# TensorE's program of a chunked delta-rule stage written as hardware loops of two tiles

### What does this kernel compute?

```python
h = _layernorm(x) * (1 + ca) + sa
q, k, v = (h @ Wq), (h @ Wk), (h @ Wv)          # heads of 16
q = _l2norm(q) / math.sqrt(D);  k = _l2norm(k)
dt = softplus(h @ Walpha + dt_bias)
alpha = exp(-exp(A_log) * dt);  beta = sigmoid(h @ Wbeta)
def step(state, inp):                            # scan over the tokens
    state = a_t[..., None, None] * state
    stored = einsum('bhij,bhj->bhi', state, k_t)
    delta = b_t[..., None] * (v_t - stored)
    state = state + einsum('bhi,bhj->bhij', delta, k_t)
    o_t = einsum('bhij,bhj->bhi', state, q_t)
out = out * rsqrt(mean(out * out) + 1e-06) * rms_w
out = out * silu(h @ Wgate) @ Wout
```

### What was edited?

TensorE's straight program over the rounds becomes a few single rounds and three hardware loops (`pe.Fori`), each with two tiles in its body, so that buffers are picked by parity; waits compare a semaphore with a register's value. The projected rows have two buffers where they had three. VectorE writes the normalized rows tile by tile to two buffers `h`, the mean and scale have two buffers, and the loads of x wait for these writes. The last decays of the groups are kept and turned after the projections, through `t1_ps` and `t2_ps`.

```diff
...
         x = [sb(f"x{i}", [P, LN, DIM]) for i in both]
+        h = [sb(f"h{i}", [P, DIM]) for i in both]
         stats = sb("stats", [P, LN, 6])
...
-        rows = [sb(f"rows{i}", [P, 4 * DIM]) for i in range(3)]
+        rows = [sb(f"rows{i}", [P, 4 * DIM]) for i in both]
...
-        last = sb("last", [P, HEADS, HEAD])
+        last = sb("last", [P, GROUPS, HEADS, HEAD])
...
+        last_ps = (t1_ps, t2_ps)
...
                 def load_x(q):
                     if q >= 2:
-                        sync.wait_ge(turned, at((q - 1) * LN))
+                        sync.wait_ge(h_ready, at((q - 1) * LN))
...
             def _(pe):
                 pe.wait_ge(consts, at(CONSTS))
 
-                def turn(n):
-
-                    if n % LN == 0:
-                        pe.wait_ge(h_ready, at(n // LN + 1))
-                    if n > 0:
-                        pe.wait_ge(hT_ready, at(n))
-                    if n > 1:
-                        pe.wait_ge(ab_copied, at(n - 1))
+                def turn(m, i):
+                    pe.wait_ge(hT_ready, at(m))
+                    pe.wait_ge(h_ready, at(m + 1))
+                    if not (isinstance(m, int) and m < 2):
+                        pe.wait_ge(ab_copied, at(m - 1))
+                    pe.sem_inc(begun, 1)
                     for k in range(HALVES):
-                        mm = pe.transpose(t1_ps[:, k * P:(k + 1) * P], x[n // LN % 2][:, n % LN, k * P:(k + 1) * P], ident[:, :])
+                        mm = pe.transpose(t1_ps[:, k * P:(k + 1) * P], h[i][:, k * P:(k + 1) * P], ident[:, :])
                     mm.then_inc(turned, 1)
...
-                def project_vk(n):
+                def project_vk(n, i):
                     pe.wait_ge(hT_ready, at(n + 1))
...
-                    if n + 1 < TILES:
+                    pe.wait_ge(rows_ready, at(n))
+                    project(i, rows_ps[:, :], slice(0, 2 * DIM), vk_done)
...
+                def project_ab(n, i, turning):
+                    if turning:
                         pe.wait_ge(hT_ready, at(n + 2))
-                    project(n, t1_ps[:, 2 * P:2 * P + AB], slice(4 * DIM, PROJ), ab_done)
-
-                def project_qg(n):
+                    project(i, t1_ps[:, 2 * P:2 * P + AB], slice(4 * DIM, PROJ), ab_done)
+
+                def project_qg(n, i):
                     pe.wait_ge(vk_copied, at(n + 1))
-                    project(n, rows_ps[:, :], slice(2 * DIM, 4 * DIM), qg_done)
...
+                def turn_rows(n, i):
                     pe.wait_ge(rows_ready, at(n + 1))
-                    if n > 0:
-                        pe.wait_ge(qkT_ready, at(n))
+                    pe.wait_ge(qkT_ready, at(n))
...
-                def multiply_pairs(n):
+                def multiply_pairs(n, i, pairs_before):
+                    if i == 0:
+                        pe.wait_ge(selected, at(pairs_before))
                     pe.wait_ge(qkT_ready, at(n + 1))
-                    if n % 2 == 0 and n > 0:
-                        pe.wait_ge(selected, at(n // 2))
+                    pe.sem_inc(begun, 1)
...
 
-                def turn_last(g, solves):
+                def turn_last(g):
                     pe.wait_ge(last_ready, at(g + 1))
-                    if solves > 0:
-                        pe.wait_ge(vw_copied, at(solves))
+                    if g >= 2:
+                        pe.wait_ge(last_copied, at(g - 1))
...
-                def solve(c, copies):
+                def solve(c, i):
+                    pe.wait_ge(vw_copied, at(c))
+                    pe.wait_ge(sides_ready, at(c + 1))
                     pe.wait_ge(blocks_ready, at(c + 1))
-                    pe.wait_ge(sides_ready, at(c + 1))
-                    if c > 0:
-                        pe.wait_ge(vw_copied, at(c))
-                    pe.wait_ge(last_copied, at(copies))
+                    pe.sem_inc(begun, 1)
...
-                turn(0)
-                copies = 0
-                for n in range(ITERATIONS):
-                    if n + 1 < TILES:
-                        turn(n + 1)
-                    if n < TILES:
-                        project_vk(n)
-                        project_ab(n)
-                    if 0 <= n - 1 < TILES:
-                        turn_rows(n - 1)
-                    if n < TILES:
-                        project_qg(n)
-                    if 0 <= n - 2 < TILES:
-                        multiply_pairs(n - 2)
-                    g, m = group_at(n)
-                    c = n - C_LAG
-                    if m == GAMMA_AT:
-                        turn_last(g, max(0, c))
-                        copies += 1
-                    if 0 <= c < TILES:
-                        solve(c, copies)
+                def step(m, i, half, turning=True, projecting=True, turning_rows=True, pairing=True, solving=True):
+                    if turning:
+                        turn(m, i)
+                    if projecting:
+                        project_vk(m - 1, 1 - i)
+                        project_ab(m - 1, 1 - i, turning)
+                    if turning_rows:
+                        turn_rows(m - 2, i)
+                    if projecting:
+                        project_qg(m - 1, 1 - i)
+                    if pairing:
+                        multiply_pairs(m - 3, 1 - i, half - 1)
+                    if solving:
+                        solve(m - SOLVE_AT, 1 - i)
+
+                def single(m, **parts):
+                    step(m, m % 2, m // 2, **parts)
+
+                def twos(first, end, **parts):
+                    with pe.Fori(first // 2, end // 2) as half:
+                        for i in range(2):
+                            step(half * 2 + i, i, half, **parts)
+
+                SOLVE_AT = C_LAG + 1
+                turn(0, 0)
+                single(1, turning_rows=False, pairing=False, solving=False)
+                single(2, pairing=False, solving=False)
+                single(3, solving=False)
+                twos(4, SOLVE_AT - 1, solving=False)
+                single(SOLVE_AT - 1, solving=False)
+                single(SOLVE_AT)
+                twos(SOLVE_AT + 1, TILES)
+                single(TILES, turning=False)
+                single(TILES + 1, turning=False, projecting=False)
+                single(TILES + 2, turning=False, projecting=False, turning_rows=False)
+                pe.wait_ge(ab_copied, at(TILES))
+                pe.wait_ge(qkT_ready, at(TILES))
+                for g in range(GROUPS - 1):
+                    turn_last(g)
+                with pe.Fori((TILES + 3 - SOLVE_AT) // 2, TILES // 2) as pair:
+                    for i in range(2):
+                        solve(pair * 2 + i, i)
+                turn_last(GROUPS - 1)
 
...
                     act.wait_ge(vk_done, at(n + 1))
-                    if n >= 3:
-                        act.wait_ge(rows_out[n % 3], 16 * (n // 3))
-                        act.wait_ge(t2_done, at(n - 2))
-                        act.wait_ge(squared, at(n - 2))
-                    act.copy(rows[n % 3][:, 0:2 * DIM], rows_ps[:, :]).then_inc(vk_copied, 1)
+                    if n >= 2:
+                        act.wait_ge(rows_out[n % 2], 16 * (n // 2))
+                        act.wait_ge(t2_done, at(n - 1))
+                        act.wait_ge(squared, at(n - 1))
+                    act.copy(rows[n % 2][:, 0:2 * DIM], rows_ps[:, :]).then_inc(vk_copied, 1)
 
...
+                def copy_last(g):
+                    act.wait_ge(last_turned, at(g + 1))
+                    act.copy(gamma_last[:, :, g * P:(g + 1) * P], last_ps[g % 2][:, 0:2 * P].rearrange("p (k c) -> p k c", k=HALVES)).then_inc(last_copied, 1)
...
-                    if m == GAMMA_AT:
-                        act.wait_ge(last_turned, at(g + 1))
-                        act.copy(gamma_last[:, :, g * P:(g + 1) * P], solve_ps[:, 0:2 * P].rearrange("p (k c) -> p k c", k=HALVES)).then_inc(last_copied, 1)
+                    if n == TILES + 2:
+                        for past in range(GROUPS - 1):
+                            copy_last(past)
                     if 0 <= c < TILES:
                         make_blocks(c)
                         copy_vw(c)
+                copy_last(GROUPS - 1)
...
                 def normalize(q):
-                    layernorm_scale(vec, seq, x[q % 2][:, :, :], moments, scale, LN, rooted, q + 1)
+                    vec.wait_ge(rooted, at(q + 1))
+                    seq.done(vec.reciprocal(scale[q % 2][:, 0, :], scale[q % 2][:, 1, :]))
+
+                def normalize_tile(n):
+                    q, j = divmod(n, LN)
                     seq.wait()
-                    vec.sem_inc(h_ready, 1)
+                    if n >= 2:
+                        vec.wait_ge(turned, at(n - 1))
+                    vec.tensor_scalar(h[n % 2][:, :], x[q % 2][:, j, :], moments[q % 2][:, 0, j:j + 1], scale[q % 2][:, 0, j:j + 1], ALU.subtract, ALU.mult).then_inc(h_ready, 1)
 
...
 
                 measure(0)
```

(47 more changed lines are left out.)

11 lines of the change are left out of this document (4 added, 7 removed).

### Where does the old version spend its time?

The page is one execution under the profiler, slowest core; times in us unless marked ns, Lnnn a source line. Parts: engine busy times, 40 slices in busy tenths (PEclk is TensorE's granted clock), DMA queues, the critical chain, the costliest instruction groups (busy, mean ns, idle before and its releaser), DMA issues. The chain is left out here.

```text
span 4018.1 us, 107610 instructions
## 1 busy us (share of the span) xinstructions
PE 2600.4 (65%) x42132; PEld 1917.5 (48%) x42132; DVE 2017.4 (50%) x5379; ACT 1331.4 (33%) x3117; POOL 780.0 (19%) x1137
## 2 busy tenths in 40 slices
PE   5986776246888845555476278778783009999900
PEld 2554544234555534443244256555562009999900
DVE  3385665734666622225502367667767004444466
ACT  3764454224666633332200043333431002222200
POOL 1221112013555510000000011011110660000066
PEclk8987777555555556667676588888995559999955
DMA  3536474663444434442196721211210522222265
GB/s 109 188 129 244 160 259 169 237 239 95 98 107 98 102 97 146 136 128 107 75 415 248 285 103 56 67 56 55 70 48 33 182 95 66 70 70 70 68 202 167
DMA packets 386623, 537.35 MB, mean 134 GB/s; under 512 B 121244, under 2 KB 314744, under 8 KB 378488
## 3 DMA queue, kind: packets, MB, share of 16 engines
q1 hardware_dynamic: 307672, 343.88, 26.0%
q0 software_dynamic: 58304, 152.42, 11.4%
q10 hardware_dynamic: 20320, 36.44, 2.4%
HBM read 327.58 MB, written 216.15 MB: 135 GB/s over the span
## 5 line engine op out<-in xcount | busy, mean ns | idle before, releaser
L1036 ACT ACTIVATE ss_write_ps<-ss_state,ss_gammas 128x64 f32<-128x64 f32 x1024 | 263.3, 303 | 197.5 <-DVE ss_state L1084 197.5
L448 PE MATMUL dc_rows_ps<-dc_weights,dc_hT 128*128 128x512 f32 x512 | 287.8, 691 | 7.3 <-issue 2.6
L2628 PE MATMUL se_up_ps<-se_xT,se_w 128*128 128x128 f32 x2176 | 267.1, 277 | 0.0
L505 PE MATMUL dc_solve_ps<-dc_sides,dc_blocks 32*32 32x32 f32 x8192 | 124.6, 227 | 216.0 <-ACT dc_blocks L599 101.7
L2636 PE MATMUL se_y_ps<-se_w,se_aT 128*128 128x256 f32 x1088 | 257.3, 380 | 0.0
L2628 PEld LDWEIGHTS se_up_ps<-se_xT,se_w 128*128 128x128 f32 x2176 | 255.6, 193 | 0.4 <-DVE se_w L2693 0.3
L2766 POOL DMA_INDIRECT cb_y<-scratch_ys,cb_to x128 | 137.3, 1073 | 564.9 <-DVE cb_to L2780 526.2
L505 PEld LDWEIGHTS dc_solve_ps<-dc_sides,dc_blocks 32*32 32x32 f32 x8192 | 111.5, 139 | 230.0 <-issue 116.5
L2693 DVE COPY se_w<-mx_weights 128x2048 f32 x136 | 166.8, 1227 | 104.1 <-issue 104.1
L2636 PEld LDWEIGHTS se_y_ps<-se_w,se_aT 128*128 128x128 f32 x1088 | 196.8, 191 | 20.7
L1203 PE MATMUL do_mix_ps<-do_u,do_blocks 32*32 32x16 f32 x8192 | 102.5, 196 | 159.3 <-issue 124.0
(11 more groups left out here) (347 smaller groups left out, 5717.2 us busy)
## 6 DMA issues: line engine op xcount, KB each, us to landing
ex_w<-in_w_all SPq DMA_DIRECT2D x64, 1024.0 KB, 21.1
scratch_rows<-dc_rows POOLq DMA_DIRECT2D x64, 512.0 KB, 4.3
scratch_vw<-dc_out POOLq DMA_DIRECT2D x64, 512.0 KB, 4.2
dc_c_rows<-scratch_rows SPq DMA_DIRECT2D x64, 384.0 KB, 4.5
scratch_xs<-wa_zeros ACTq DMA_DIRECT2D x34, 512.0 KB, 14.6
se_xs<-scratch_xs SPq DMA_DIRECT2D x136, 128.0 KB, 2.1
scratch_ys<-se_y SPq DMA_DIRECT2D x136, 128.0 KB, 1.7
ss_wq_rows<-scratch_vw SPq DMA_DIRECT2D x128, 128.0 KB, 2.3
```

Of the source, the lines that this page charges most:

```text
L448: mm = pe.matmul(to, hT[n % 2][:, k, :], weights[:, k, columns], start=(k == 0), stop=(k == HALVES - 1), skip_group_check=True)
L505: mm = pe.matmul(solve_ps[tokens, :].rearrange("p (a f) -> p a f", a=2)[:, :, h * HEAD:(h + 1) * HEAD], blocks[c % 2][tokens, h, :, :].rea ...
L1036: ins = act.activation(write_ps[b][:, k, 0:WIDTH], state[b][:, k, :], ACT.Copy, scale=gammas[i][:, b, k, c:c + 1])
L2628: mm = pe.matmul(up_ps[i % 2][:, c * P:(c + 1) * P], w[i % (2 * AHEAD)][:, k * DFF + c * P:k * DFF + (c + 1) * P], xT[i % 2][:, k, :], sta ...
```

### What were the times without the change?

| what | value |
|---|---|
| median of three | 4024.93 us |
| the profiled execution's own time | 4019.74 us |
| its span | 4018.1 us |
| TensorE matmul busy | 2600.4 us (65%), 42132 records |
| TensorE weight load busy | 1917.5 us (48%) |
| VectorE busy | 2017.4 us (50%) |
| ScalarE busy | 1331.4 us (33%) |
| GpSimd busy | 780.0 us (19%) |
| instruction queues q8 and q14 | 3.87 MB and 0.75 MB |

### What was expected?

TensorE was taken to bound the chunk stage's stretch from 331 to 666 us. A gain of 50 of 51.5 us, plus 10, less 20, made 40 us: 3983 us, range 3930 to 4040.

### What happened to the run time?

Change in run time: -2.2%.

The kernel after takes 3933.45 us (median of four, 3929.47 to 3938.48) against 4025.15 us: a ratio of 0.9777, 95% interval 0.9757 to 0.9797. The prediction was 3983 us, with a range of 3930 to 4040: the way was right, and the gain, 92 us, was more than twice the 40 us forecast. The profiled execution spans 3929.6 us.

What follows compares the result with a forecast made beforehand.

Steps and rivals of the forecast that it cites:

- the price of the holes: Chunk stage, 331 to 666 us: 50 of the 51.5 us that TensorE waits only for its own instructions would be gained.
- the charge for the couplings: Chunk stage: two row buffers and layer norm a tile at a time were taken to cost 20 us for both.
- the holes are the program arriving late: Chunk stage, 331 to 666 us: 51.5 us of waits read as the straight program arriving late under loaded DMA engines (0.56).
- a body of about 550 matmuls: Loop bodies of the chunk stage: the state scan's loop, of that size, shows no such wait, so most of 51.5 us goes.
- The rival that ends slower: Chunk stage: couplings stall TensorE about 2 us in each of 64 tiles, 128 us against 60 gained, about 4090 us; slower 0.16.
- little is won while only solves run: Chunk stage, 666 to 902 us: TensorE is busy only 83.96 of 236 us, so little gain was expected.
- 10 us can be had before the first solve: Chunk stage, 50 to 331 us: a gain of 10 us, called a guess.
- Nothing was taken for register waits: TensorE's loops in the chunk stage: the register waits were given no cost in the sum.

### Why the prediction had the sign right and the size wrong

The main cause of the gain: TensorE's straight program is fetched in 16 KB packets of 256 instructions, and in bursts of small matmuls (128 of them with 128 weight loads in 1.28 to 2.05 us) the next packet comes late. A loop with about 1,100 instructions in its body is not fetched again. With the three loops written out as straight code and all else of the change kept, the kernel took 4105.07 us against 3933.45 us, so the loops bring 172 us. Of these, 94 us only pay for signals that TensorE gives itself in the new program (it raises the semaphore `begun`, for which no engine waits) and that cost time in straight code: without the signals the straight form took 4011.05 us, ratio 0.9985 to the kernel before (0.9964 to 1.0007). Against that form the loops bring 78 us, 62 us of them in the stretch where projection and solve overlap (335.0 to 272.9 us).

The step that failed is the price of the holes, and with it the charge for the couplings. The prediction counted 50 us of idle time, nothing for TensorE's clock, and took off 20 us for tighter couplings. The runs showed 24.3 us of idle time, 38.9 us of busy time through the clock, and no cost of the couplings.

- That the holes are the program arriving late, and that loops end them: right. In the overlap stretch the instruction queue went from 58 packets to 6, and the issue waits at solves and pairs from 51.5 to 4.1 us. That it takes loaded DMA engines (share 0.56) was not shown: the straight output stage, with a DMA share of 0.40, has 135.6 us of such waits.
- That a body of about 550 matmuls, some 1,100 instructions, stays resident: right, by analogy with the state scan. With four tiles in a body, about 2,200 instructions, it was fetched at every turn and the kernel took 4045.54 us.
- That 50 us of holes are worth 50 us: wrong in its parts. The stretch shrank by 63.2 us, and that this is as near to 50 as it is, is luck: one part was too large and the other missing. Idle time fell by only 24.3 us, since TensorE then waits for blocks, sides and pairs instead; but the busy time of the same matmuls fell by 38.9 us, as the mean granted clock rose from 0.79 to 0.90, that is, more of the time at 2.4 and less at 1.2 GHz. The prediction had no term for the clock, and this missing term is its largest error. That holes alone take the clock down was shown in the kernel after with a pause of 2.76 us in each solve: the clock fell to 0.74 and busy time rose by 49.6 us, with 7 packets on the queue. The Trainium skill, page "TensorE: Matmul & The Clock Gate", section "What's actually happening", says that the low level is the default and activity releases it. The chunk stage of the kernel after agrees (0.94 where TensorE is busy 235.38 of 273.70 us, 0.51 where it is busy 80.89 of 223.60 us); the state scan behind it does not follow so simply, with the clock at 0.50 while TensorE is busy 417.19 of 497.80 us.
- That the two couplings cost 20 us: wrong as well. Two row buffers and layer norm a tile at a time, put alone in the kernel before, took 4025.84 against 4025.42 us. GpSimd's long wait, 271.3 us, was slack. The rival that ends slower rested on these couplings too and falls with them.
- That little is won while only solves run: wrong by 11.8 us (235.4 to 223.6 us). The straight form without the signals has 235.7 us there, so the loop brings it. Holes inside the solves fell from 23.5 to 15.0 us and the waits for ScalarE's blocks from 74.0 to 69.2 us; TensorE is busy there only a third of the time, yet a hole in a solve lies in the chain from ScalarE's blocks to its copy. With the program straight and its packets' borders late in the solves, 108 us more of holes than in the kernel before (131.6 against 23.5 us) made this stretch 60 us longer (295.6 us), so a little over half of their length counted.
- That 10 us can be had before the first solve: near in the number, 7.7 us, but not shown to be the loops' doing. The straight form without the signals had its first solve at 322.8 us, the kernel after at 323.7 us, and the two couplings alone moved it from 331.4 to 325.5 us.
- Nothing was taken for register waits, and they were not measured by themselves; what shows is 4.6 us at the loop's turns in the overlap stretch. What the prediction passed over is the signal that TensorE gives itself ahead of each turn, pair and solve. Three of them a tile, added alone to the kernel before, made it 4084.6 us, 59 us slower; in the change's straight form they cost 94 us. In the resident loops the fetch that they delay is gone.

The sum as it should have stood: first stretch 7.7, overlap 24.3 idle and 38.9 busy, last 11.8 us, together 82.7 us, with nothing taken off for the couplings. The traces differ by 5.8 us more in the rest of the program, which is not explained.

Why the straight form is 80 us slower than the kernel before is shown in the main: 60 us lie in the stretch with solves alone, and idle instructions ahead, which move the packets' borders, bring back 55 us of them; most of the rest, 11 us before the first solve and 12 us in the overlap, goes with the signals. Open is how a signal ahead of a burst delays the fetch, and by what the borders' place decides the length of a hole.

### What carries over to other kernels?

Where a profile shows TensorE waiting for nothing in the middle of a run of small matmuls, count the instructions between the holes and look at the instruction queue: if they match, write the program as a loop and keep the body under the size that stayed (about 1,100 instructions here; bodies of 2,150 and 2,200 did not stay and their stretches were slower than with straight code). Price a hole with the clock it costs, not only with its length; in the stretch bound by TensorE that was the larger half (38.9 of 63.2 us). Search the other stages for the same sign: two tiles a round, a deeper pipeline and a resident loop in the output stage brought another 117 us together. In code that stays straight, leave out signals of TensorE to itself ahead of a burst.

### What did the runs show of the hardware?

- TensorE's instructions arrive in packets of 16 KB, 256 instructions (58 packets, 0.95 MB in a stretch of the kernel before), and work resumes 2.2 to 3.0 us after a packet starts. A loop body too long to stay is fetched at every turn: 71 packets in a stretch where the straight program took 58.
- 176 idle instructions ahead of a stage started it 14 us later and yet made a straight program 36 us faster: where the packets' borders fall matters.
- Signals of TensorE to itself take 0.14 us each in a row of them (20 in 2.76 us), and the turn of a loop up to 0.5 us. Three a tile ahead of the bursts of a straight program made it 59 us slower.
- Pauses of 2.76 us, one a solve, took the mean granted clock of a stretch from 0.90 to 0.74.
